# Self attention's fills in a new order, its output norm batch by batch, and the last layer norm in parts of twelve and four row tiles

### What does this kernel compute?

```python
x = _layernorm(x + attn(x))          # 4 heads of 64, rms-normed queries and keys, softmax
x = _layernorm(x + xattn(x, ctx))    # 16 heads, rotary keys, clipped scores
x = _layernorm(x + ffn(x))           # latent attention, then 8 experts, two for each row
```

### What was edited?

The fills are spread anew over a batch's units: QK of the next batch at units 1 to 3 (two at unit 1), V at units 2, 3, 5 and 7, the rms root after unit 4 instead of unit 5, ST still at unit 6, and N, O, Y at other units; the end of the last batch keeps its order. The output norm (bias, statistics, scaling) of batch b-1 is done at units 6 and 7 of batch b, and only the last batch's at the end. The last norm works on twelve tiles and then four; of the four, ScalarE scales two and VectorE two; the store is in four pieces instead of two.

```diff
-        prep = {0: [("T", k) for k in range(KD)], 6: [("ST", a) for a in range(2 * AP2)]}
-        for i in range(TB):
-            prep[1 + i] = [("QK", i), ("V", i)]
-        late = {5: (0, [("N", 0)]), 6: (0, [("O", 0)]), 1: (-1, [("N", 1)]), 2: (-1, [("O", 1)]), 3: (-1, [("Y", 0)]), 4: (-1, [("Y", 1)])}
+        prep = {0: [("T", k) for k in range(KD)], 1: [("QK", 0), ("QK", 1)], 2: [("QK", 2), ("V", 0)], 3: [("QK", 3), ("V", 1)],
+                5: [("V", 2)], 6: [("ST", a) for a in range(2 * AP2)], 7: [("V", 3)]}
+        ROOT = TB
+        late = {1: [(-1, ("N", 1))], 2: [(-1, ("O", 1))], 3: [(-1, ("Y", 0))], 5: [(-1, ("Y", 1)), (0, ("N", 0))], 7: [(0, ("O", 0))]}
+        end = {1: [(-1, ("N", 1))], 2: [(-1, ("O", 1))], 3: [(-1, ("Y", 0))], 4: [(-1, ("Y", 1))]}
...
-            if w in late and 0 <= b + late[w][0] < B:
-                out += [(b + late[w][0], f) for f in late[w][1]]
             if b + 1 < B:
                 out += [(b + 1, f) for f in prep.get(w, [])]
+            out += [(b + d, f) for d, f in (late if g < NU else end).get(w, []) if 0 <= b + d < B]
...
-            for i in range(TB):
-                for f in prep[1 + i]:
+            for w in sorted(prep)[1:]:
+                for f in prep[w]:
+                    if f == ("ST", 0):
+                        rms(0)
                     prepare(0, f)
-            rms(0)
-            DONE = NT - TB
...
-                if b + 1 < B and w == TB + 1:
+                if b + 1 < B and w == ROOT:
                     rms(b + 1)
-                if g == NU - 2:
-                    add_bias(0, DONE)
-                if g == NU - 1:
-                    out_stats(0, DONE)
-                if g == NU + 1:
-                    out_norm(0, DONE)
-            add_bias(DONE, NT)
-            out_stats(DONE, NT)
-            out_norm(DONE, NT)
+                if 0 < b < B and w == TB + 2:
+                    add_bias(b - 1)
+                if 0 < b < B and w == TB + 3:
+                    out_stats(b - 1)
+                    out_norm(b - 1)
+            add_bias(B - 1)
+            out_stats(B - 1)
+            out_norm(B - 1)
...
-        TO = NT // 2
+        FIRST_OUT = NT - TB
...
-            for n in range(NT // TO):
-                sp.wait_ge(m["final"], UP + (n + 1) * TO)
-                sp.dma_start(out.rearrange("b (i p) d -> p (b i) d", p=P)[:, n * TO:(n + 1) * TO, :], X[:, n * TO:(n + 1) * TO, :]).then_inc(m["stored"], 16)
-            sp.wait_ge(m["stored"], 16 * (NT // TO))
+            for n in range(NB):
+                t0, t1 = n * TB, (n + 1) * TB
+                if n < NB - 1:
+                    sp.wait_ge(m["final"], UP + t1)
+                else:
+                    sp.wait_ge(m["final"], UP + t1 - TB // 2)
+                    sp.wait_ge(m["last_out"], UP + TB // 2)
+                sp.dma_start(out.rearrange("b (i p) d -> p (b i) d", p=P)[:, t0:t1, :], X[:, t0:t1, :]).then_inc(m["stored"], 16)
+            sp.wait_ge(m["stored"], 16 * NB)
...
-            for t in range(NT):
-                act.wait_ge(m["out_ready"], UP + t // TO + 1)
+            for t in range(NT - TB // 2):
+                act.wait_ge(m["out_ready"], UP + t // FIRST_OUT + 1)
...
-            for half in range(NT // TO):
-                t0 = half * TO
-                for n in range(t0 // TB, (t0 + TO) // TB):
+            for part, (t0, t1) in enumerate(((0, FIRST_OUT), (FIRST_OUT, NT))):
+                for n in range(t0 // TB, t1 // TB):
...
+            for t in range(NT - TB // 2, NT):
+                n = t - FIRST_OUT
+                nc.vector.tensor_scalar(X[:, t, :], X[:, t, :], mv[:, n, 0:1], rstd[:, t:t + 1], ALU.subtract, ALU.mult).then_inc(m["last_out"], 1)
```

More of the change, by code:

```diff
@@ L521, in rms, with add_bias, out_stats, out_norm @@
                 nc.vector.tensor_tensor(heads, heads, rn[:, :].unsqueeze(2).broadcast_to([P, TB * AG, AD]), ALU.mult).then_inc(m["scaled"], 1)
[L523 to L531, removed]
+            def add_bias(b):
+                x = X[:, b * TB:(b + 1) * TB, :]
+                dve.wait_ge(m["y_added"], UP + 2 * (b + 1))
+                ch.step(nc.vector.tensor_tensor(x, x, bo[:, :].unsqueeze(1).broadcast_to([P, TB, D]), ALU.add))
+            def out_stats(b):
+                t = slice(b * TB, (b + 1) * TB)
+                layer_norm_stats(nc, ch, [X[:, b * TB + i, :] for i in range(TB)], st, mv[:, t, :], rstd[:, t], tmp, 1e-5)
+            def out_norm(b):
+                for t in range(b * TB, (b + 1) * TB):
+                    last = nc.vector.tensor_scalar(X[:, t, :], X[:, t, :], mv[:, t, 0:1], rstd[:, t:t + 1], ALU.subtract, ALU.mult)
                 ch.step(last)
@@ L1587 @@
 NX = 6
-ME_SEMS = ("dve_steps", "iota_ready", "masks_ready", "xn_ready", "tp_full", "tp_free", "lg_full", "diff_ready",
+ME_SEMS = ("last_out", "dve_steps", "iota_ready", "masks_ready", "xn_ready", "tp_full", "tp_free", "lg_full", "diff_ready",
            "ediff_ready", "scaled", "copied", "chosen", "ranked", "slots_ready", "tiles_ready", "x2_added", "x_turned", "t_ready", "h_full", "silu_ready",
@@ L1936, in _ @@
                         ch.step(nc.vector.tensor_tensor(x, x, y_in[j][:, n * TB:(n + 1) * TB, :], ALU.add))
[L1937 to L1940, removed]
+                r = rstd[:, t0:t1]
+                layer_norm_stats(nc, ch, xs[t0:t1], st, mv, r, tmp, 1e-5)
+                nc.vector.scalar_tensor_tensor(shift[:, t0:t1], mv[:, 0:t1 - t0, 0], -1.0, r, ALU.mult, ALU.mult).then_inc(m["out_ready"], 1)
+                dve.wait_ge(m["out_ready"], UP + part + 1)
+            for t in range(NT - TB // 2, NT):
+                n = t - FIRST_OUT
+                nc.vector.tensor_scalar(X[:, t, :], X[:, t, :], mv[:, n, 0:1], rstd[:, t:t + 1], ALU.subtract, ALU.mult).then_inc(m["last_out"], 1)
 def program(nc, x, w, out, until=9):
```

### What does the profiler show before the change?

One profiled execution on the slowest core, in us unless ns is written; L12 is line 12 of the kernel. 1 busy time (PEld: TensorE's weight loads), 2 busy tenths in 40 slices (PEclk: granted clock), 3 DMA queues, 4 the chain that ended last, 5 costly groups with the idle time before them and its releaser, 6 DMA issues. The chain is left out here.

```text
span 1815.5 us, 25251 instructions
## 1 busy us (share of the span) xinstructions
PE 1528.4 (84%) x8962; PEld 947.0 (52%) x8962; DVE 1136.4 (63%) x2071; ACT 834.1 (46%) x1447; POOL 261.6 (14%) x233
## 2 busy tenths in 40 slices
PE   3778874999999999999999998957999997419991
PEld 2444443555446544464444654435666664419991
DVE  4454466678775787757867579747878876402214
ACT  1455433454553445535454354404757774204442
POOL 3100000221121211212112121110000000152220
PEclk9899987999999999999999999977989999559996
DMA  3100002000000001000000000025000001522224
GB/s 119 47 1 1 1 1 62 1 13 13 30 19 1 13 13 34 14 2 11 13 13 12 7 8 12 13 73 114 2 1 1 1 1 47 198 99 66 74 65 147
DMA packets 63258, 61.78 MB, mean 34 GB/s; under 512 B 20544, under 2 KB 54336, under 8 KB 62880
## 3 DMA queue, kind: packets, MB, share of 16 engines
q1 hardware_dynamic: 59728, 50.83, 9.5%
q0 software_dynamic: 3408, 9.34, 1.4%
HBM read 41.21 MB, written 18.81 MB: 33 GB/s over the span
## 5 line engine op out<-in xcount | busy, mean ns | idle before, releaser
L1073 DVE TENSOR_SCALAR xa_ex<-xa_ex 128x1024 f32<-128x1024 f32 x256 | 183.2, 716 | 182.7 <-ACT xa_ex L960 181.5
L960 ACT ACTIVATE xa_ex<-xa_p_s 128x1024 f32<-128x1024 f32 x256 | 261.0, 1022 | 45.2 <-PE xa_p_s L818 44.5
L818 PE MATMUL xa_p_s<-xa_qT,xa_kT 64*128 64x512 f32 x1024 | 255.9, 617 | 10.2 <-ACT xa_kT L915 5.7
L829 PE MATMUL xa_p_o<-xa_ex,xa_kv 128*64 128x512 f32 x1024 | 252.0, 610 | 13.7 <-DVE xa_ex L1073 13.7
L1082 DVE TENSOR_TENSOR xa_acc<-xa_acc,xa_ex 128x1024 f32<-128x1024 f32 x192 | 256.1, 1334 | 6.6
L908 ACT ACTIVATE xa_kv<-xa_p_bg 128x512 f32<-128x512 f32 x128 | 77.0, 602 | 231.2 <-PE xa_p_bg L768 231.1
L757 POOL TENSOR_TENSOR xa_kv<-xa_t 128x256 f32<-128x256 f32 x64 | 67.2, 1050 | 724.5 <-DVE xa_t L989 724.5
L829 PEld LDWEIGHTS xa_p_o<-xa_ex,xa_kv 128*64 128x64 f32 x1024 | 61.6, 136 | 187.0 <-issue 149.3
L818 PEld LDWEIGHTS xa_p_s<-xa_qT,xa_kT 64*128 64x128 f32 x1024 | 87.0, 185 | 117.0 <-issue 58.9
L1460 ACT ACTIVATE la_prob<-la_p_s,la_nmx 128x512 f32<-128x512 f32 (+3 forms) x256 | 118.0, 534 | 35.1 <-DVE la_nmx L1557 34.0
L768 PE MATMUL xa_p_bg<-xw_wkv_hi,xa_cT_hi 128*128 128x256 f32 x512 | 113.6, 303 | 7.7 <-ACT xa_cT L902 4.1
(11 more groups left out here) (288 smaller groups left out, 2580.1 us busy)
## 6 DMA issues: line engine op xcount, KB each, us to landing
xa_rcp<-xa_inverse_rows SPq DMA_DIRECT2D x62, 128.0 KB, 2.8
rows<-la_blank SPq DMA_DIRECT2D x39, 129.0 KB, 4.4
me_xt<-rows SPq DMA_DIRECT2D x39, 129.0 KB, 2.1
xw_cx<-in_ctx SPq DMA_DIRECT2D x4, 1024.0 KB, 5.4
me_w1s<-in_L_ffn_w SPq DMA_DIRECT2D x8, 512.0 KB, 10.6
me_w2s<-in_L_ffn_w SPq DMA_DIRECT2D x8, 512.0 KB, 10.2
me_w1s<-routed SPq DMA_DIRECT2D x8, 512.0 KB, 7.5
xw_cx<-in_L_xattn_Wkv SPq DMA_DIRECT2D x4, 512.0 KB, 5.3
```

The source lines that it names most:

```text
L818: last = nc.tensor.matmul(p_s[:, u % 2, j, :], kT[rows, p % 2, c * P:(c + 1) * P], qT[rows, p % 2, :], start=True, stop=True)
L829: last = nc.tensor.matmul(p_o[j * XD:(j + 1) * XD, :], kv[:, p % 2, c, P + j * XD:P + (j + 1) * XD], ex[:, u % 4, j, :], start=(c == 0), s ...
L960: nc.scalar.activation(ex[:, u % 4, :, :], p_s[:, u % 2, :, :], ACT.Exp, scale=XD ** -0.5).then_inc(m["exp_ready"], 1)
L1073: nc.vector.tensor_scalar(e, e, LO, HI, ALU.max, ALU.min).then_inc(m["clipped"], 1)
```

### What were the times without the change?

| | before |
|---|---|
| time, median of 3 runs | 1813.57 us (1811.25 to 1818.22) |
| profiled execution | 1817.26 us, span 1815.5 us |
| TensorE (PE) busy | 1528.4 us, 84% |
| VectorE (DVE) busy | 1136.4 us, 63% |
| ScalarE (ACT) busy | 834.1 us, 46% |
| mean granted TensorE clock | 0.924 |

### What did the forecast say?

Where the change acts, chains between engines were taken to bound the kernel. Savings of 9, 2, 4 and 4.5 us, less 3 us charged, summed to 16.5 us, so 1797 us, range 1785 to 1806.

### What happened to the run time?

About level: a run takes 0.35% less time than it did.

The kernel takes 1809.7 us after the change and 1815.05 us before it (medians of 20 runs each on the same chip). The ratio is 0.9965, with a 95% interval of 0.9954 to 0.9977: by it 6.3 us faster, with bounds of 4.2 and 8.3 us; the medians themselves lie 5.4 us apart. Five of the 20 executions after the change took 1802.6 to 1803.3 us and the other fifteen 1808.4 to 1815.3 us, and one of ten of the kernel with GpSimd's work held took 1932.4 us at a granted clock of 0.806, which its ratio leaves out. The forecast was 1797 us.

A forecast was written before the change was run, and what follows sets the result against it.

The forecast's parts named there:

- 9 us from the root: Self attention's batches: taking the rms root after unit 4 instead of 5 saves an estimated 3 us in each of three.
- the first preparation: Preparation ahead of the first batch: V now runs while the root is taken, an estimated 2 us saved.
- the end of self attention: Output norm of twelve tiles goes from the end: 2.1 us saved outright and an estimated 2 us more, 4 us counted.
- the last norm: Kernel's very end: ScalarE scales two tiles instead of eight, 3.0 us less; half-size last store, 1.5 us; together 4.5 us.
- the norms moved into the batches: Bias, statistics and scaling take 6.9 us of VectorE, mostly beside value products; 1.5 us charged for each of two batches.
- After unit 4 the root runs beside the value products and V, Y and N: Self attention's batches: TensorE's work covers the root, ST finds its input ready one unit later; 3 us saved per batch.
- The slower side of my forecast: Root and norm delay uncovered maxima, 5 and 6 us in each of three batches; about 1823 us, chance of slower 0.03.
- The 2.1 us from the shorter bias: End of self attention: a batch's bias takes 1.22 us instead of 3.35 us before a unit's maxima, saving 2.1 us outright.
- The 2 us more from shorter idling: End of self attention: TensorE's 6.21 us idling shortens, and an estimated 2 us more is saved behind the bias.

### Why was the forecast wrong?

The forecast was 1797 us: 9 us from the root (VectorE's rms root of the next batch's queries and keys) taken one unit earlier in three batches, 2 us from the first preparation, 4 us from the end of self attention, 4.5 us from the last norm, less 3 us for the norms moved into the batches. The direction was right. By the ratio the measured gain is 6.3 us (4.2 to 8.3) where 16.5 us, by the change of the earlier median of 1813.57 us, were forecast.

**The main cause.** The gain comes from the two ends: 3.7 us in the last norm (35.9 to 32.2 us from the issue of the last loads) and 2.8 us in the tail of self attention, which runs from unit 1 of the last batch to the end of the norm (54.42 to 51.59 us). The three batches ahead of the tail, in which the largest term was expected, took 158.39 us before and 158.09 us after. The same self attention as before took 162.88 us there in another execution, so they may have gained up to 4.8 us; 6 us net were forecast (9 less 3). The root was moved, and TensorE's wait for it moved along: 2.09 us ahead of the transposed queries, with more behind it, became 5.29 us (first batch) and 4.43 us (second and third) ahead of P of unit 5, the transposes of that unit's probabilities. With the root taken ahead of one copy that waits for TensorE, and nothing else changed, the batches took 142.70 us. The sum of the places that took part (0.3 us in the batches, 2.8 us in the tail, 3.7 us at the end, 1.4 us ahead of the first QK, the first projection that prepares the next batch) is 8.2 us, inside the interval, with the uncertainty of the batches in it.

**The step that failed: "After unit 4 the root runs beside the value products and V, Y and N".** In the first batch it runs beside V and N alone, 1.4 us of TensorE's work (87.80 to 89.22 us), and not beside the value products. VectorE worked in the order of its program, and the change put the root behind the copy of unit 4's P. TensorE makes P only after the value products, so VectorE idled 4.58 us through these 3.65 us of work and P's first transposes, and the root began when they were over (87.46 against 85.78 us). Unit 5's maxima, and with them the exponential and P, then stood behind all of the root. With nothing changed but the root taken ahead of that copy, it ran from 81.18 to 86.15 us beside the value products (81.13 to 84.78) and the transposes behind them, the wait ahead of unit 5's P fell to 0.62 us, the batches took 142.70 us, and the kernel took 1795.21 us (ratio to the kernel before 0.9891, 0.987 to 0.9913). By the two ratios that is 13.4 us below the changed kernel, more than the 9 us that I had put on the root. With the root put back after unit 5 and all else as changed, the batches took 158.16 us and the kernel 1810.37 us: whether the root stands behind the copies of unit 4 or of unit 5 makes no difference that these runs show. The slower side of my forecast, maxima delayed by the root with nothing to cover them, 5 us in each batch, named this mechanism, and 5.29, 4.43 and 4.43 us of waiting came; what it missed is that the old place had cost about as much. Its 1823 us does not follow from its terms either: 5 and 6 us in three batches are 33 us, and less the 2, 4 and 4.5 us saved elsewhere that gives about 1836 us. It also counts the norm in three batches, where the sum counts it in two.

**What the idle time costs beyond itself.** In the changed kernel's first batch the granted clock was 0.93 of full speed, and TensorE's work took 40.46 us; with the root ahead of the copy there was no long wait, the clock was 1.00, and the same work took 38.15 us. In the other two batches the clock (0.97 against 0.97, and 0.97 against 0.96) and the busy time stayed, so the cost showed in one batch of three. Behind the 5.29 us wait the granted clock was 0.50, and scores took 2.08 us that took 1.13 us elsewhere. The Trainium skill, "TensorE: Matmul & The Clock Gate", Part 1, says that the clock has two levels, 1.2 and 2.4 GHz, and falls after idling; the trace agrees (2.08 against 1.13 us for the same four matmuls). My sum had no term for this.

**The first preparation.** I expected 2 us because V now runs while the root is taken. The root did start earlier (43.55 against 45.45 us), but its first instruction took 3.85 instead of 1.59 us, ending in both kernels with a subtraction on GpSimd (at 47.35 and 47.00 us), and the first transposes of queries and keys began at 52.33 instead of 51.98 us. With that subtraction held back until the root was done, the instruction took 0.18 us and the transposes began at 48.66 us. The Trainium skill, "SBUF — State Buffer", section "Who interferes with whom", says that VectorE and GpSimd share a pair of ports, that `tensor_scalar` can enter the mode that takes it where its operands allow, and that the one that comes second blocks until the other instruction is over; the trace agrees (3.85 us beside the subtraction, 0.18 us without). The 1.4 us still gained ahead of the first QK came later, though the last V now stands behind the transposes: the clock from the transposes to the first QK was 0.85 instead of 0.57, and TensorE was busy there for 9.65 instead of 12.06 us. So this term came near its size by luck; why the clock was higher there was not tried.

**The end of self attention** was put at 4 us and gave 2.8 us. The 2.1 us from the shorter bias came as forecast. The 2 us more from shorter idling did not: the value products behind it took 5.52 us, where they had taken 5.87 us. The wait ahead of P was still 3.64 us, and they ran at a granted clock of 0.66; at 1.00 they take 3.65 us.

**The norms inside the batches** were put at 1.5 us each. In the second batch TensorE waits 1.65 us for unit 7's exponential, behind the bias, and 1.13 us for the next batch's normalised rows, behind the scaling; the first batch, which holds no norm, waits 0.40 us and nothing at these places. So 2.4 us of waits for each of two batches are what the trace shows, more than I charged; what they cost by themselves was not tried, nor what the new spread of the fills gives by itself.

**The last norm** was put at 4.5 us and gave 3.7 us, in the changed kernel and by itself alike. The two tiles on ScalarE took 1.09 us instead of 4.04 us for eight, as forecast, and from ScalarE's end to the end of the span it took 3.35 instead of 4.84 us, the 1.5 us of the shorter store. But that last scaling began 27.7 us after the issue of the loads instead of 27.1 us, which the sum left out.

### What carries over to other kernels?

When work is moved "beside" work of another engine, read what its own engine does just ahead of it: when it first waits for the other engine's result, as VectorE did here, it does not start the moved work before the cover is over. Look for the idle time of the engine that shall do the work (here 4.58 us on VectorE during 3.65 us of value products), and put the work at its start. Price the old place as well as the new one: here both cost about the same. A wait on the engine that sets the pace costs itself (4.4 to 5.3 us in each batch here) and can cost slower work behind it (2.3 us in one batch of three).

### What did the runs show beyond that?

- A 128x32 instruction of VectorE took 3.85 us beside a GpSimd subtraction, and 0.18 us with GpSimd still; in the kernel before, a copy out of PSUM and reductions beside the same subtraction kept their 0.69 and 0.68 us.
- Two executions of the same self attention differed by 4.5 us in its batches (158.39 and 162.88 us), with granted clocks of 0.94 and 0.91 in the second batch.
- The experts' stage, which no experiment touched ahead of its last norm, took 243.6 us from its first statistics to the issue of the last loads in the changed kernel's profile, and 237.0 us in that with the root after unit 5. Two whole spans may differ by this alone, so stages have to be compared.
